# Projections of keys and values merged into the attention steps of the pair of heads before, one layout of the keys, low values taken by VectorE from PSUM

## The chip, the cores and the metric

The kernel runs on the eight cores of one Trainium2 chip. Two cores share a batch entry, and each has half of its 256 latents as queries. The metric is the time on the device in microseconds (us) of the slowest core.

## The reference

The whole is a perceiver layer: cross attention from 256 latents to 4096 context tokens and the latents themselves, then a self attention of the latents, then a mixture of experts. The change lies in the cross attention alone, which is

```python
x = layer_norm(x, ln_m_g, ln_m_b)                      # context, 4096 x 256 per batch entry
lat = layer_norm(latents, ln_l_g, ln_l_b)              # latents, 256 x 256
q = lat @ Wq                                           # 16 heads of 64
kv = jnp.concatenate([x, lat], axis=1) @ Wkv           # 4352 tokens
k, v = jnp.split(kv, 2, axis=-1)
dots = jnp.einsum('bhid,bhjd->bhij', q, k) * scale
attn = jax.nn.softmax(dots, axis=-1)
out = jnp.einsum('bhij,bhjd->bhid', attn, v)
return out @ Wout
```

## The kernel before

The precision of fp32 is kept on 16-bit matmuls by splitting each operand into a high and a low part. A product of two split operands is three matmuls: high by high, high by low, low by high.

The 16 heads go in 8 pairs (`PAIRS`), and the 4352 tokens in 17 slots of 256 (`NS`, `SLOT`). In `main()` of the function `cross_attention` each pair has two phases.

The projection phase (`project_step`, L682) makes for each slot, on TensorE, the keys of two heads (`key_step`, six matmuls of 256 columns), a guess of the scores from the high parts alone (`guess_step`, four matmuls over 64 rows, two heads by two halves of the queries), and the values (`value_step`, twelve matmuls of 128 columns). The guess is there for its maximum: VectorE reduces it for each slot (`max_step`, L543), and the overall maximum of a query (L564, L567) becomes the shift of the softmax. ScalarE copies each key out of PSUM (`key_step`, L389: high parts; L390: an fp32 copy `Kf` of one head), VectorE takes the low part of one head from PSUM (L525) and GpSimd that of the other from the fp32 copy (L292). The high parts of both heads are brought to a second tile `KU` by DMAs on the sync queue (`COPIES`, L259), with a row of constants below them. Values go the same way: ScalarE makes an fp32 copy `Vf` (L409) and the high part (L410), and GpSimd subtracts (L307).

The attention phase (`attend_step`, L724) makes the scores of a slot with eight matmuls of 256 columns: `KS` by `QA` over 128 rows (high and low keys by high queries) and `KU` by `QB` over 65 rows (high keys by low queries, and in the last row the shift). ScalarE takes the exponential (L419), VectorE and GpSimd the low part of the probabilities, five eighths and three eighths of the columns (L551, L316). TensorE multiplies the high probabilities with high and low values (L707, eight matmuls of 129 columns) and the low ones with the high values (L719, eight of 65). At the end of a pair VectorE adds up and divides the output (L577 to L584).

All orders are written out by hand: each engine has its own queue in order of the program, and semaphores stand between them. `start_pair` issues the next pair's query and first key before the last value products of the old pair. Scores, keys, values have two buffers each in PSUM; `psK` also holds the output sums, `acc`.

Of the kernel before, what the change touches and what calls it, by code (L numbers as in the profile page):

```python
# [15 lines left out]
P = 128  # L16
# [48 lines left out]
G_LAG, V_LAG = 1, 4  # L65
LATE_STEPS = [0]
EARLY_V = NS - len(LATE_STEPS)
LATE_V = {s: EARLY_V + i for i, s in enumerate(LATE_STEPS)}


def cross_attention(nc, ins, xs, ident, weights, experts):

    with ExitStack() as ctx:
# [3 lines left out]
        def sem(name):  # L77
# [11 lines left out]
        KS = sb("KS", [P, 2, NTOK], F16)  # L89
        KU = sb("KU", [P, 2, NTOK], F16)  # L90
# [3 lines left out]
                KS[:, :, :].rearrange("p h n -> p (h n)").bitcast(F32)[:, 0:DC * 2 * INNER])]  # L94
# [5 lines left out]
        Kf = sb("Kf", [P, 2, SLOT], F32)  # L100
        Vf = sb("Vf", [P, 2, SLOT], F32)
        QA = sb("QA", [P, 2, NLAT], F16)
        QB = sb("QB", [P, 2, NLAT], F16)
# [15 lines left out]
        tops = sb("tops", [P, 4], F16)  # L119
# [3 lines left out]
        spare = sb("spare", [P, 5], F32)  # L123

        psK = ctx.enter_context(nc.psum_tensor("psK", [P, 2, 512], F32))
        psV = ctx.enter_context(nc.psum_tensor("psV", [P, 2, 512], F32))
        psS = ctx.enter_context(nc.psum_tensor("psS", [P, 2, 1024], F32))
        acc = psK[:, :, :].rearrange("p h (i v) -> p h i v", i=2)

        def k_psum(s):  # L130

            if s == 0:
                return psS[:, 1, 512:512 + SLOT]
            if s < 3:
                return psV[:, s - 1, 0:SLOT]
            return psK[:, s % 2, 0:SLOT]

        psT = (psV, psK)
# [25 lines left out]
        k_lo2 = sem("k_lo2")  # L164
        k_copied = sem("k_copied")
# [9 lines left out]
        row_ready2 = sem("row_ready2")  # L175
# [47 lines left out]
        AHEAD = 1  # L223
        COPIES = [(0, 1), *((s, 4) for s in range(1, NS, 4))]
        K_COPIED = 16 * 2 * len(COPIES)
# [11 lines left out]
        def _(sp):  # L237
# [16 lines left out]
            for p in range(PAIRS):  # L254
                for first, count in COPIES:
                    cols = slice(first * SLOT, (first + count) * SLOT)
                    sp.wait_ge(k_hi, p * NS + first + count)
                    for h in range(2):
                        sp.dma_start(KU[0:64, h, cols], KS[64 * h:64 * h + 64, h, cols]).then_inc(k_copied, 16)  # L259

        @block.gpsimd
        def _(pool):
            nc.gpsimd.memset(spare[:, 0:1], 0.0).then_inc(v_lo, AHEAD)
            nc.gpsimd.memset(spare[:, 1:2], 0.0).then_inc(rest_pool, AHEAD)
            nc.gpsimd.memset(spare[:, 4:5], 0.0).then_inc(k_lo2, AHEAD)
# [9 lines left out]
            nc.gpsimd.memset(KU[64:65, :, :], ROW_UP).then_inc(consts, 1)  # L275
            pool.wait_ge(consts, 5)
# [12 lines left out]
            def key_step(at, s):  # L289
                cols = slice(s * SLOT, (s + 1) * SLOT)  # L290
                pool.wait_ge(k_hi, at + s + 1)
                nc.gpsimd.tensor_tensor(KS[0:64, 1, cols], Kf[64:128, s % 2, :], KS[64:128, 1, cols],  # L292
                                        ALU.subtract).then_inc(k_lo2, 1)

            def main():
                pool.wait_ge(xt_lo, len(POOL_LO))
                key_step(0, 0)
                for p in range(PAIRS):  # L300
                    at = p * NS

                    def value_step(s, buf, keys):
                        tiles = ds(s * 4, 4)
                        pool.wait_ge(v_hi, at + s + 1)
                        pool.wait_ge(k_lo2, at + keys + AHEAD)
                        nc.gpsimd.tensor_tensor(vflat[:, tiles, XDH + 1:VW],  # L307
                                                Vf[:, buf, :].rearrange("p (t d) -> p t d", d=XDH),
                                                vflat[:, tiles, 0:XDH], ALU.subtract).then_inc(v_lo, 1)

                    def prob_step(s, buf):
                        pool.wait_ge(probs, at + s + 1)
                        if s >= 2:
                            pool.wait_ge(pv, at + s - 1)
                        hi = PR[:, buf, :].bitcast(BF16)[:, 2 * CUT + 1::2]
                        nc.gpsimd.tensor_tensor(PL[:, buf, CUT:], PR[:, buf, CUT:], hi,  # L316
                                                ALU.subtract).then_inc(rest_pool, 1)

                    for s in range(1, NS):
                        if s > V_LAG:  # L320
                            pool.wait_ge(v_lo, at + s - V_LAG + AHEAD)
                        key_step(at, s)
                        if s >= V_LAG:
                            value_step(s - V_LAG, (s - V_LAG) % 2, s + 1)
                    for s in range(NS - V_LAG, EARLY_V):
                        value_step(s, s % 2, NS)
                    for s in range(NS):
                        prob_step(s, s % 2)
                        if s in LATE_V:
                            value_step(LATE_V[s], LATE_V[s] % 2, NS)  # L330
                    pool.wait_ge(rest_pool, at + NS + AHEAD)
                    if p + 1 < PAIRS:
                        key_step(at + NS, 0)
# [1232 lines left out]
```

## Time and profile before

| | before |
|---|---|
| median of 3 runs | 675.61 us (674.78 to 675.74) |
| profiled execution, span | 674.2 us |
| spans of the eight cores | 669.8 to 674.2 us |
| TensorE busy | 576.3 us, 85% |
| VectorE busy | 488.2 us, 72% |
| ScalarE busy | 471.5 us, 70% |
| GpSimd busy | 468.6 us, 70% |

The profile is of one execution, on its slowest core. The engines are named PE (TensorE matmuls), PEld (its weight loads, which lie beside matmuls), DVE (VectorE), ACT (ScalarE), POOL (GpSimd) and SP (the sync queue). A busy PE isn't PE at its peak, since matmuls are pipelined and each lasts longer than the distance to the next. L525 is line 525 of the kernel. A timeline row gives start and duration in us, the engine, its line, the operation, the tile written and those read, the shapes, how many instructions are merged in the row, and in brackets the idle time of the engine before it and who ended it.

### The profile page before, as it was taken

To read this page: it belongs to the slowest core of one execution; us is meant where nothing else is said; L and a number is where in the kernel's file an instruction comes from. 1 tells how busy PE (TensorE), PEld (TensorE's weight loads), DVE (VectorE), ACT (ScalarE), POOL (GpSimd) and SP (SyncE) were. 2 spreads that over 40 slices of the span, in tenths; PEclk is the share of its full clock that TensorE was granted. 3 is DMA by queue.
4 is the path that set the end of the run, shared out by engine and by line. 5 is a ranking of instruction groups with operands and counts; after the bars stand their busy time and mean duration, and the time that the engine had idled before them with its cause. 6 is when DMAs were issued, how large, how long until landed. Compare 5 with 4: busy or idle time off the path is not lost. (4 is left out here: it accounts for less than half of the span.)

```text
span 674.2 us, 17635 instructions; the slowest of 8 cores (669.8 to 674.2 us)
## 1 busy us (share of the span) xinstructions
PE 576.3 (85%) x6906; PEld 454.3 (67%) x6906; DVE 488.2 (72%) x746; ACT 471.5 (70%) x1003; POOL 468.6 (70%) x488
## 2 busy tenths in 40 slices
PE   0045999999999999999999999999999997695887
PEld 0034678777967886797789679877967885463454
DVE  3699885697589659767965995697589652665985
ACT  3475786697679668866976886787679673364773
POOL 6627569777967886696779678767967881341695
PEclk9996899999999999999999999999999997655899
DMA  7941910011001001100100020011001000970000
GB/s 195 324 73 54 255 43 2 6 40 26 3 20 34 17 3 35 33 2 19 36 18 2 20 49 2 6 32 34 2 21 33 18 2 1 278 237 1 0 1 8
DMA packets 25874, 33.54 MB, mean 50 GB/s; under 512 B 3904, under 2 KB 20672, under 8 KB 25024
## 3 DMA queue, kind: packets, MB, share of 16 engines
q1 hardware_dynamic: 25792, 32.41, 18.0%
q8 instruction: 55, 0.90, 0.6%
q14 instruction: 27, 0.22, 0.1%
HBM read 23.36 MB, written 0.13 MB: 35 GB/s over the span
## 5 line engine op out<-in xcount | busy, mean ns | idle before, releaser
L316 POOL TENSOR_TENSOR PL<-PR 128x384 f16<-128x384 f32 x136 | 196.5, 1451 | 12.5 <-ACT PR L419 2.0
L551 DVE TENSOR_TENSOR PL<-PR 128x640 f16<-128x640 f32 x136 | 120.9, 893 | 101.3 <-ACT PR L419 101.3
L419 ACT ACTIVATE PR<-psS 128x1024 f32<-128x1024 f32 x136 | 139.6, 1026 | 64.4 <-PE psS L696 55.9
L543 DVE TENSOR_REDUCE maxes<-psS 128x4 f32<-128x1024 f32 x136 | 165.8, 1224 | 4.0
L292 POOL TENSOR_TENSOR KS<-Kf,KS 64x256 f16<-64x256 f32 x136 | 91.5, 673 | 62.2 <-ACT Kf L390 62.1
L307 POOL TENSOR_TENSOR VP<-Vf,VP 128x256 f16<-128x256 f32 x136 | 89.0, 654 | 37.9 <-ACT VP L410 24.0
L389 ACT ACTIVATE KS<-psK 64x256 f16<-64x256 f32 x224 | 84.8, 379 | 10.7 <-PE psK L609 9.4
L707 PE MATMUL psK<-VP,PR 128*128 128x129 f16 x1088 | 84.6, 220 | 1.7 <-ACT PR L419 1.7
L696 PE MATMUL psS<-QA,KS 128*128 128x256 f16 x544 | 81.9, 273 | 2.2 <-DVE KS L525 2.2
L696 PE MATMUL psS<-QB,KU 65*128 65x256 f16 x544 | 80.6, 272 | 0.0
L707 PEld LDWEIGHTS psK<-VP,PR 128*128 128x128 bf16 x1088 | 71.2, 98 | 7.9 <-POOL VP L307 2.9
L609 PE MATMUL psV<-Wqkv_hi,XT_hi 128*128 128x128 f16 x544 | 76.1, 221 | 0.0
L609 PE MATMUL psV<-Wqkv_hi,XT_lo 128*128 128x128 f16 x544 | 74.8, 219 | 0.0
L609 PE MATMUL psV<-Wqkv_lo,XT_hi 128*128 128x128 f16 x544 | 74.8, 219 | 0.0
L409 ACT ACTIVATE Vf<-psV 128x256 f32<-128x256 f32 x136 | 52.5, 386 | 26.0 <-PE psV L609 20.1
L678 PE MATMUL psS<-KS,QA 64*128 64x256 f16 x544 | 54.0, 277 | 14.7 <-DVE maxes L543 9.4
L696 PEld LDWEIGHTS psS<-QB,KU 65*128 65x128 f16 x544 | 52.5, 97 | 6.6
L719 PE MATMUL psK<-VP,PL 128*128 128x65 f16 x1088 | 55.5, 194 | 1.4 <-POOL PL L316 1.2
L609 PEld LDWEIGHTS psV<-Wqkv_hi,XT_hi 128*128 128x128 f16 x544 | 37.7, 98 | 24.9 <-ACT VP L410 18.5
L410 ACT ACTIVATE VP<-psV 128x256 f16<-128x256 f32 x136 | 52.4, 385 | 0.0
L525 DVE SCALAR_TENSOR_TENSOR KS<-psK,KS 64x256 f16<-64x256 f32 x112 | 46.8, 418 | 4.8 <-ACT Kf L390 0.3
L696 PEld LDWEIGHTS psS<-QA,KS 128*128 128x128 f16 x544 | 44.0, 98 | 7.8 <-DVE KS L525 3.5
(258 smaller groups left out, 1055.4 us busy)
## 6 DMA issues: line engine op xcount, KB each, us to landing
W_late<-in_experts SPq DMA_DIRECT2D x11, 768.0 KB, 12.2
KU<-KS SPq DMA_DIRECT2D x64, 128.0 KB, 2.3
W_early<-in_experts SPq DMA_DIRECT2D x6, 768.0 KB, 13.4
W_early<-in_ctx SPq DMA_DIRECT2D x4, 1024.0 KB, 20.5
KS<-in_L_xattn_Wkv SPq DMA_DIRECT2D x1, 2048.0 KB, 14.6
OT<-in_L_xattn_Wq SPq DMA_DIRECT2D x1, 1024.0 KB, 8.0
Wout<-in_L_xattn_Wout SPq DMA_DIRECT2D x1, 1024.0 KB, 27.1
KU<-KS SPq DMA_DIRECT2D x16, 32.0 KB, 1.9
```

The lines of the kernel that those rows point to most:

```text
L292: nc.gpsimd.tensor_tensor(KS[0:64, 1, cols], Kf[64:128, s % 2, :], KS[64:128, 1, cols], ALU.subtract).then_inc(k_lo2, 1)
L307: nc.gpsimd.tensor_tensor(vflat[:, tiles, XDH + 1:VW], Vf[:, buf, :].rearrange("p (t d) -> p t d", d=XDH), vflat[:, tiles, 0:XDH], ALU.sub ...
L316: nc.gpsimd.tensor_tensor(PL[:, buf, CUT:], PR[:, buf, CUT:], hi, ALU.subtract).then_inc(rest_pool, 1)
L389: nc.scalar.activation(KS[rows, h, s * SLOT:(s + 1) * SLOT], k[rows, :], ACT.Copy, scale=KV_DOWN)
L419: nc.scalar.activation(PR[:, buf, :], psS[:, buf, :], ACT.Exp, scale=S_SCALE).then_inc(probs, 1)
L543: nc.vector.tensor_reduce(maxes[:, ds(s, 1), :], psS[:, buf, :].rearrange("p (u n) -> p u n", u=4), AX.X, ALU.max).then_inc(guess_read, 1)
L551: nc.vector.tensor_tensor(PL[:, buf, 0:CUT], PR[:, buf, 0:CUT], hi, ALU.subtract).then_inc(rest_dve, 1)
L609: last = nc.tensor.matmul(out, w, m, start=(i == 0), stop=(i == len(pairs) - 1))
L678: last = nc.tensor.matmul(psS[:, buf, u * SLOT:(u + 1) * SLOT], QA[rows, h, i * P:(i + 1) * P], KS[rows, h, ds(s * SLOT, SLOT)], start=Tru ...
L696: last = nc.tensor.matmul(out, k, q, start=(part == 0 and t == 0), stop=(part == 1), skip_group_check=True)
L707: nc.tensor.matmul(acc[:, h, i, 0:VW], hi[:, 2 * a + 1:2 * (a + P):2], vflat[:, ds(s * 4 + t * 2 + h, 1), :], start=s < 1 and t == 0 and i ...
L719: last = nc.tensor.matmul(acc[:, h, i, 0:XDH + 1], PL[:, buf, a:a + P], vflat[:, ds(s * 4 + t * 2 + h, 1), 0:XDH + 1], start=False, stop=F ...
```

## The change

The two phases of a pair no longer stand one behind the other. There are nine stages (`STAGES`) of 17 steps. A step of stage j makes key, guess and value of pair j and scores, exponential and value products of pair j - 1. The first stage has projections alone, the last has attention alone.

- Order on TensorE in a middle step: guess of the slot before, scores of this slot, shift, key, high and low value products of the slot before, value of two slots before. At the first step of a stage the overall maximum is turned, the next query is made, and the shift waits for both.
- Keys and queries have one layout: `KT` and `QT`, both heads in the two halves of the partitions, high and low part side by side. Scores are twelve matmuls over 64 rows, the two heads by turns, in place of four over 128 and four over 65. The shift is added by two more of 512 columns over 64 rows (`ones` by `QR`). The tile `KU` and its DMAs are gone.
- ScalarE copies a key or a value once, as its high part. VectorE takes both low parts from PSUM. The fp32 copies are gone, and GpSimd keeps the low probabilities alone.
- PSUM: the output sums have two banks of their own; key and value products have one buffer each, but for the first stage, where they have two; guess and scores have one each, but for the first and the last stage.

```diff
+            def query_step(p):
+                act.wait_ge(q_proj, p + 1)
+                nc.scalar.activation(QT[:, p % 2, 0, :], psS[:, 1, 0:NLAT], ACT.Copy, scale=KV_DOWN).then_inc(q_hi, 1)
+            def key_step(n):
+                act.wait_ge(k_proj, n + 1)
+                s = n % NS
+                nc.scalar.activation(KT[:, 0, s * SLOT:(s + 1) * SLOT], k_psum(n), ACT.Copy,
+                                     scale=KV_DOWN).then_inc(k_hi, 1)
...
+            def value_step(n):
+                tiles = ds(n % NS * 4, 4)
+                dve.wait_ge(v_hi, n + 1)
+                nc.vector.scalar_tensor_tensor(vflat[:, tiles, XDH + 1:VW],
+                                               v_psum(n).rearrange("p (t d) -> p t d", d=XDH), KV_DOWN,
+                                               vflat[:, tiles, 0:XDH], ALU.mult, ALU.subtract).then_inc(v_lo, 1)
...
             def main():
...
+                for j in range(STAGES):
                     for s in range(NS):
...
+                        n = j * NS + s
+                        if s == 0 and j == 0:
+                            query_step(0)
+                        if n > 0 and n <= PAIRS * NS:
+                            max_step(n - 1)
+                        if s == 0 and j > 0:
+                            value_step(n - 2)
+                            top_step(j - 1)
+                            value_step(n - 1)
+                            if j >= 2:
+                                heads_step(j - 2)
+                            if j < PAIRS:
+                                query_step(j)
+                        if j > 0:
+                            prob_step(n - NS)
+                        if j < PAIRS:
+                            key_step(n)
+                            if s >= V_LAG:
+                                value_step(n - V_LAG)
...
+                def key_step(n):
+                    p, s = divmod(n, NS)
...
+                    if n < NS:
+                        if n >= 2:
+                            pe.wait_ge(k_lo, n - 1)
+                    else:
+                        pe.wait_ge(k_lo, n)
+                        if s == 0:
+                            pe.wait_ge(row_ready, p)
+                    project(k_psum(n), p * P + INNER, slice(s * SLOT, (s + 1) * SLOT)).then_inc(k_proj, 1)
...
+                    for k, q in TERMS:
+                        for t in range(2):
+                            for h in range(2):
+                                rows = slice(64 * h, 64 * h + 64)
+                                nc.tensor.matmul(psS[:, score_buf(m), h * 512 + t * NLAT:h * 512 + (t + 1) * NLAT],
+                                                 KT[rows, k, ds(s * SLOT + t * P, P)], QT[rows, p % 2, q, :],
+                                                 start=(k == 0 and q == 0 and t == 0), stop=False, skip_group_check=True)
+
+                def score_shift(m):
+
+                    for h in range(2):
+                        rows = slice(64 * h, 64 * h + 64)
+                        last = nc.tensor.matmul(psS[:, score_buf(m), h * 512:(h + 1) * 512], ones[rows, :],
+                                                QR[rows, :].unsqueeze(1).broadcast_to([64, 2, NLAT]),
+                                                start=False, stop=True, skip_group_check=True)
+                    last.then_inc(scores, 1)
...
+                for j in range(1, STAGES):
+                    for s in range(NS):
+                        n = j * NS + s
+                        m = n - NS
+                        if s == 0:
+                            guess_step(n - 1)
+                            value_step(n - 2)
+                            score_main(m)
+                            if j > 1:
+                                pv_high(m - 1)
+                                pv_low(m - 1)
+                            shift_rows(j - 1)
+                            value_step(n - 1)
+                            if j < PAIRS:
+                                query_step(j)
+                            pe.wait_ge(row_ready, j)
+                            score_shift(m)
+                            if j < PAIRS:
+                                key_step(n)
+                            continue
+                        if j < PAIRS:
+                            guess_step(n - 1)
+                            score_main(m)
+                            score_shift(m)
+                            key_step(n)
+                            pv_high(m - 1)
+                            pv_low(m - 1)
+                            if s >= V_LAG:
+                                value_step(n - V_LAG)
```

## Rows read from the trace of the kernel before

**Rows 1.** The page, 40 equal slices: TensorE's granted clock in tenths.

```profile
PEclk9996899999999999999999999999999997655899
```

**Rows 2.** Table by stretches: busy us of PE, PEld, DVE, ACT, POOL; clock; DMA.

```profile
100.00:300.00 200.00, 193.51 (x2630) 159.15 (x2627) 148.33 (x194) 152.85 (x331) 156.44 (x166) 1.00 0.08 19
...
309.45:370.37 60.92, 58.84 (x799) 47.91 (x796) 46.23 (x61) 46.98 (x106) 47.03 (x52) 1.00 0.09 21
```

**Rows 3.** Timeline of one attention step and the start of the next.

```profile
301.56 0.60 PE L696 MATMUL psS<-QA,KS 128*128 128x256 f16 x4
...
302.44 0.62 PE L707 MATMUL psK<-VP,PR 128*128 128x129 f16 x8
302.64 1.02 ACT L419 ACTIVATE PR<-psS 128x1024 f32<-128x1024 f32 x1 [0.55 <-PE psS L696]
...
302.89 0.41 PE L719 MATMUL psK<-VP,PL 128*128 128x65 f16 x8
303.14 0.60 PE L696 MATMUL psS<-QA,KS 128*128 128x256 f16 x4
```

**Rows 4.** Timeline of one projection step: first key, guess, first value, next key.

```profile
266.43 0.38 PE L609 MATMUL psK<-XT_hi,Wqkv_hi 128*128 128x256 f16 x2
...
267.18 0.39 PE L678 MATMUL psS<-KS,QA 64*128 64x256 f16 x4
...
267.51 0.29 PE L609 MATMUL psV<-Wqkv_hi,XT_hi 128*128 128x128 f16 x2
...
268.19 0.38 PE L609 MATMUL psK<-XT_hi,Wqkv_hi 128*128 128x256 f16 x2
```

**Rows 5.** Timeline near the start of a pair: VectorE's output, a waiting guess.

```profile
312.75 0.42 DVE L577 COPY o_sum<-psK 128x256 f32<-128x256 f32 x1
...
313.67 0.42 DVE L584 TENSOR_TENSOR O<-o_sum,r 128x256 f32<-128x256 f32 x1
...
315.85 0.39 PE L678 MATMUL psS<-KS,QA 64*128 64x256 f16 x4 [0.80 <-DVE maxes L543]
```

**Rows 6.** Timeline from the projections to the attention of a pair.

```profile
338.51 2.36 DVE L543 TENSOR_REDUCE maxes<-psS 128x4 f32<-128x1024 f32 x2
...
340.89 0.42 DVE L525 SCALAR_TENSOR_TENSOR KS<-psK,KS 64x256 f16<-64x256 f32 x1
...
341.34 1.22 DVE L543 TENSOR_REDUCE maxes<-psS 128x4 f32<-128x1024 f32 x1
341.37 0.61 PE L696 MATMUL psS<-QA,KS 128*128 128x256 f16 x4 [0.27 <-DVE KS L525]
...
342.91 0.17 DVE L567 TENSOR_SCALAR tops<-mx 128x4 f16<-128x4 f32 x1
```

**Rows 7.** Groups of instructions: count, busy us, mean ns of one, idle before.

```profile
L316 POOL TENSOR_TENSOR PL<-PR 128x384 f16<-128x384 f32 x136 | 196.5, 1451 | 12.5 <-ACT PR L419 2.0
L551 DVE TENSOR_TENSOR PL<-PR 128x640 f16<-128x640 f32 x136 | 120.9, 893 | 101.3 <-ACT PR L419 101.3
...
L307 POOL TENSOR_TENSOR VP<-Vf,VP 128x256 f16<-128x256 f32 x136 | 89.0, 654 | 37.9 <-ACT VP L410 24.0
...
L410 ACT ACTIVATE VP<-psV 128x256 f16<-128x256 f32 x136 | 52.4, 385 | 0.0
```

**Rows 8.** Timeline of the start: VectorE's first main step, two guesses.

```profile
66.65 0.84 DVE L531 SCALAR_TENSOR_TENSOR QB<-psS,QA 64x256 f16<-64x256 f32 x2
...
68.09 0.61 PE L678 MATMUL psS<-KS,QA 64*128 64x256 f16 x4 [3.64 <-DVE QA L533]
...
73.69 0.39 PE L678 MATMUL psS<-KS,QA 64*128 64x256 f16 x4
```

**Rows 9.** Timeline of the last pair's end on TensorE.

```profile
552.40 0.62 PE L707 MATMUL psK<-VP,PR 128*128 128x129 f16 x8
...
555.31 0.40 PE L719 MATMUL psK<-VP,PL 128*128 128x65 f16 x8 [0.71 <-POOL PL L316]
```

**Rows 10.** Groups of instructions: weight loads of the guess.

```profile
L678 PEld LDWEIGHTS psS<-KS,QA 64*128 64x128 f16 x544 | 16.0, 94 | 44.4 <-DVE maxes L543 21.3 <-issue 19.2 <-DVE QA L533 3.9
```

More of the change, by code:

```diff
@@ L60, in mean_and_rstd @@
     link(nc.vector.tensor_tensor(rstd, rstd, work[1], ALU.mult))
[L65 to L68, printed above, removed]
+STAGES = PAIRS + 1
+V_LAG = 2
 def cross_attention(nc, ins, xs, ident, weights, experts):
@@ L274, in _ @@
             pool.wait_ge(consts, 4)
-            nc.gpsimd.memset(KU[64:65, :, :], ROW_UP).then_inc(consts, 1)
-            pool.wait_ge(consts, 5)
+            nc.gpsimd.memset(tops[:, :, :], 0.0).then_inc(consts, 1)
+            nc.gpsimd.memset(ones[:, :], 0.0).then_inc(consts, 1)
+            pool.wait_ge(consts, 6)
+            for row in (0, 64):
+                nc.gpsimd.memset(ones[row:row + 1, :], ROW_UP).then_inc(consts, 1)
+            pool.wait_ge(consts, 8)
             def prep():
@@ new lines, in value_step @@
+                def value_step(n):
+                    p, s = divmod(n, NS)
+                    if n < NS:
+                        if n >= 2:
+                            pe.wait_ge(v_lo, n - 1)
+                    else:
+                        pe.wait_ge(v_lo, n)
+                    out = v_psum(n)
+                    for t in range(2):
+                        last = product(out[:, t * P:(t + 1) * P],
+                                       [(XT[x][:, c, ds(s * SLOT + t * P, P)], W[w][:, c, ds(p * P + 2 * INNER, P)])
+                                        for w, x in TERMS for c in range(DC)])
+                    last.then_inc(v_proj, 1)
@@ new lines, in guess_step @@
+                def guess_step(n):
+                    p, s = divmod(n, NS)
+                    if s == 0:
+                        pe.wait_ge(q_lo, p + 1)
+                    if n >= NS:
+                        pe.wait_ge(guess_read, n)
+                    elif n >= 2:
+                        pe.wait_ge(guess_read, n - 1)
+                    pe.wait_ge(k_hi, n + 1)
+                    for i in range(IH):
+                        for h in range(2):
+                            u = h * IH + i
+                            rows = slice(64 * h, 64 * h + 64)
+                            last = nc.tensor.matmul(psS[:, guess_buf(n), u * SLOT:(u + 1) * SLOT],
+                                                    QT[rows, p % 2, 0, i * P:(i + 1) * P],
+                                                    KT[rows, 0, ds(s * SLOT, SLOT)], start=True, stop=True)
+                    last.then_inc(guess, 1)
@@ new lines, in pv_low @@
+                def pv_low(m):
+                    s = m % NS
+                    pe.wait_ge(rest_dve, m + 1)
+                    pe.wait_ge(rest_pool, m + 1)
+                    for h in range(2):
+                        for t in range(2):
+                            for i in range(IH):
+                                a = h * 512 + t * NLAT + i * P
+                                last = nc.tensor.matmul(acc[:, h, i, 0:XDH + 1], PL[:, m % 2, a:a + P],
+                                                        vflat[:, ds(s * 4 + t * 2 + h, 1), 0:XDH + 1],
+                                                        start=False, stop=False, skip_group_check=True)
+                    last.then_inc(pv, 1)
@@ L797, in _ @@
             pe.wait_ge(w_lo, len(W_PIECES))
[L798 removed]
+            pe.wait_ge(consts, 8)
             main()
```

456 lines of the change are left out of this document (157 added, 299 removed).

## Prediction

> **What bounds the kernel now.** I first read the clock that TensorE is granted, in the page's forty slices [rows 1]: from about 75 to 555 us it is full, its upper level of 2.4 GHz. The table by stretches [rows 2] says how full each engine is over 200 us in the middle: TensorE 193.5, VectorE 148.3, ScalarE 152.9, GpSimd 156.4. So the question is what one step costs TensorE, and how long it waits at the seams between pairs of heads.
>
> The timeline of one attention step [rows 3] has no hole on TensorE: scores 301.56 to 302.44 (0.88 for eight matmuls of 256 columns, 0.11 each), high values 0.45, low values 0.25, next step at 303.14. The step is 1.58. GpSimd's low part takes 1.45 [rows 7] and is nearly as full. The timeline of a projection step [rows 4] gives key 0.75, guess 0.33, value 0.68, together 1.76. The 0.75 holds six slots of 0.11 and about 0.10 before the guess; the guess is four matmuls over 64 rows each. Four together take 0.39 [rows 4], where four full-height ones of the same 256 columns take 0.60 [rows 3], two slots more: so the two heads run side by side, two slots for four matmuls. Another 0.10 lies behind them. These 0.10 are a drain each time TensorE goes between 64-row and full-height matmuls.
>
> Now a whole pair, from one query product to the next: 309.45 to 370.37, 60.92 [rows 2]. Seventeen steps of 1.76 and 1.58 are 56.8, the query product 0.66, the four row matmuls about 0.3: 57.8. The other 3.1 us are seams: a guess near the pair's start waits 0.80 for VectorE [rows 5], and there are more such holes around it and ahead of the first high values.
>
> **The change, part by part.** The steady merged step. Key, value, guess and both value products are the same matmuls. The scores change: before, four over 128 rows and four over 65, eight slots, 0.88. After, twelve over 64 rows, two heads side by side, thus six slots of 0.11 = 0.66, and the shift: two of 512 columns side by side, one slot of twice the length, 0.22. Sum 0.88: nothing won, nothing lost. Guess, scores and shift stand together, so a step still has two drains. Merged step 1.76 + 1.58 - 0.88 + 0.88 = 3.34. The trace has no run of more than two 64-row slots at full clock. Bounds: 0.11 per slot (what full-height slots do in a row [rows 3]) and 0.12 (the second slot of a guess). I take 0.11, since the first slot after a drain is 0.12 in full-height runs too: four matmuls at 341.37 last 0.61 where four others last 0.60 [rows 3, 6]. By 0.12 a step costs 0.08 more.
>
> Does anything hold TensorE in that step? I let one step run from the start of its guess, with the durations of [rows 3, 6, 7]. Guess 0.10 to 0.33, scores to 0.99, shift to 1.21, key 1.31 to 1.97, high values to 2.42, low to 2.67, value to 3.34. A result is there about 0.16 after its last slot, and the next engine starts 0.04 later [rows 3]. ScalarE: exponential 1.41 to 2.44, key copy to 2.83, value copy 3.54 to 3.93. VectorE: the low probabilities 2.47 to 3.36, low key to 3.8, low value 3.96 to 4.38, and the next maximum, ready at 3.87, 4.38 to 5.6. Of 3.34 us VectorE works 1.22 + 0.89 + 0.42 + 0.42 = 2.95. GpSimd works 1.45. The copies of ScalarE are taken at what the present copy of 128x256 values takes, 0.39. The low value on VectorE is new; the nearest rows are the low key's 0.42, the same length in half the partitions, and the 0.65 that GpSimd takes for it now, and I take 0.42, the engine's own. TensorE asks for each of them later: the key's buffer (now one for all steps) at 4.65, free at 3.8; the value's at 6.0, free at 4.38; GpSimd's low probabilities, ready at 3.9, at 5.8. The narrowest cover is 0.85 us at the key's buffer. It goes if VectorE's four steps come that much later.
>
> Removed at no gain in time: the fp32 copies of ScalarE and one of its two key copies in each step, GpSimd's low part of a key and of the values (0.65 [rows 7]), VectorE's copy of the query, the DMAs of the keys to a second layout on the sync queue, and a GpSimd memset while the weights load. All this lies beside TensorE's work, which has no hole in either step; what it frees are engines that don't bound. The cover is the 1.58 and 1.76 of TensorE itself; ScalarE keeps 1.02 + 0.39 + 0.39 = 1.8 of 3.34.
>
> The seam, seven times. I count from the end of a steady step. The guess runs. The value product of slot 15 waits for the single buffer: result 0.16, copy 0.42 later, low value 0.45 more, 0.08 back: TensorE starts it at 1.12, having been free at 0.43. It ends at 1.79; scores to 2.54, high and low to 3.35 (another pair of drains). VectorE has taken the last maximum by 2.3, this value by 2.8, and the overall maximum and its scaling by 3.34 (from 342.56 to 343.08, 0.52 [rows 6]). Row matmuls 3.42 to 3.53, value of slot 16 to 4.2, query to 4.86. ScalarE copies the shift by 4.15. Shift 4.96 to 5.18, key to 5.93. The first guess of the next pair needs the low query. VectorE takes low value 16 to 5.2, then the old pair's output, 1.34 for four operations [rows 5], then the low query: 6.9. TensorE waits from 6.0 to 7.0. Then two steps are a little late, and the first of them has no value product; the third ends at 12.8. With fourteen steps of 3.34 a stage is 59.6 against 60.92: 1.3 won, seven times less a small gain of 0.2 in the first (no old output).
>
> The start. VectorE is through with the preparation at 66.65 [rows 8], and that does not move. The query must now wait until ScalarE has taken all transposes out of PSUM; VectorE needs their last result for its own last preparation step, so this can't be later than 66.65. Until about 73.4 TensorE ran at its lower level (four guess matmuls last 0.61 at 68.09 and 0.39 at 73.69 [rows 8]). A first-stage step at half clock is 3.3 long, so only two are done by then, and the third maximum starts at 74.1. From there the buffers are double and either TensorE at 1.76 or VectorE decides: maximum, low key and low value. Two maxima in a row take 2.36, so the second starts 0.08 before the end of the first, whereas from a low key to a maximum it is 0.45, 0.03 more than the key's 0.42 [rows 6]. The bounds are (1.22 + 0.42 + 0.42) less 0.24, 1.82, and plus 0.09, 2.15 a step. I take 1.82: what all today's 0.03 cases have in common is an operand that begins at another partition, and the new ones all begin at partition 0. Fourteen steps bring the last maximum to 99.6 and the seam's start to 98.5. By 2.15 it is 4.6 us later.
>
> The Trainium skill, page "VectorE: DVE Perf Modes", section "Two Vector instructions with no wait between them", says an instruction is held until all earlier ones have finished where its operands begin in another quadrant of partitions than the last ones did, else it may start earlier. By that the step is 1.82, and the trace agrees with 0.08 of overlap for two maxima and none from low key to maximum.
>
> The end. The last stage has no projections, and two score buffers: scores 0.66, shift 0.22, two drains 0.20, values 0.45 and 0.25: 1.78 a step against 1.58, since a step with both heights now drains twice. Seam 6.66 (the first high values wait until VectorE has read the sums of the pair before), fifteen steps 26.7, and from the last shift to the last low values about 3.1, as now from 552.40 to 555.55 [rows 9]; less the tail of the last step counted twice, 35.8.
>
> The sum: 98.5 + 59.4 + 6 x 59.6 + 35.8 = 551.3, against 555.55 now. Before 61 us and behind 555 us nothing changes. 4.2 us less. The profiled span is 674.2 and the median of the runs 675.61, 1.4 more; taken off the median, 671.4.
>
> **The rivals.** A, slower: 64-row slots go at 0.12 in long runs. Eight slots by 17 by 8 steps by 0.01 are 10.9 us: 682.3. It decides from 0.114 a slot on. For it speaks the guess's own 0.12, against it the full-height run. Chance 0.12.
>
> B: VectorE becomes the bound of the merged step. If the low value takes GpSimd's 0.65, its work is 3.18, and with 0.4 us of waiting for ScalarE 3.6 a step: 119 steps by 0.25 is 30 us, 701. Against it: every such form on VectorE takes 0.42. Chance 0.07.
>
> C: the seams cost 1 us more each, since a long chain over three engines stands there, each hand-over reckoned at its shortest: 8 us, 679. Chance 0.10.
>
> D, faster: the two waits of the seam (0.7 and 1.0) mostly vanish, because VectorE is ahead of my reckoning: 12 us, 659 to 665. Chance 0.13.
>
> E: weight loads of 64-row matmuls aren't hidden behind matmuls on the same rows. A load lasts 94 ns [rows 10]; seven slots more a step by 0.09 by 136 are 86 us: 757. Against it: the second pair of a guess starts 0.12 after the first and not 0.2. Chance 0.02.
>
> The Trainium skill, page "TensorE: Matmul & The Clock Gate", section "Part 3: Packing small matmuls — row/col tiling", says that a weight load overlaps a running matmul only when their row groups differ. That is rival E; the trace contradicts it so far, for runs of two.
>
> **How the numbers follow.** The forecast itself has 0.56; its own range is 667 to 676, of which about a fifth lies within 0.2% of now. 0.2%, 1.35 us, is what a measurement of this kernel can tell from no change. Faster: 0.44 of the forecast and D, 0.57. Same: 0.12. Slower: A, B, C and E, 0.31. The range takes in A and C and the upper part of D and leaves out B, E and the rest: 660 to 684.
>
> **What would show it.** Right: merged steps of 3.34 with no hole on TensorE; 64-row slots of 0.11 with both heads starting together; a seam-to-seam time near 59.6 with waits of 0.7 for a low value and about 1 us for the low query; first stage ending near 98.5; last stage steps of 1.78; the last low values at about 551. Wrong: scores longer than 0.66 (A, E), TensorE waiting for a low key in every step (B), larger idle times ahead of the guesses of each pair's first slots (C), a first-stage step of 2.1 on VectorE, or a clock below full.

## The result and the profile after

The changed kernel takes 670.75 us (median of 4 runs, 669.97 to 671.11), the kernel before 675.56 beside it: ratio 0.993, 95% interval 0.9916 to 0.9944. Forecast were 671.4, range 660 to 684. The profiled execution took 670.57 us with a span of 668.8 on its slowest core (666.0 to 668.8 over the eight).

The page of the changed kernel, busy times:

```profile
PE 574.7 (86%) x7706; PEld 451.0 (67%) x7706; DVE 505.4 (76%) x857; ACT 333.2 (50%) x587; POOL 275.4 (41%) x216
```

ScalarE lost 138 us and GpSimd 193 us of work, VectorE gained 17, and TensorE has 1.6 less than it had. Between the second and the eighth query product the changed kernel takes 358.1 us (100.55 to 458.68) and the kernel before 365.5 (126.72 to 492.19), 7.3 less. Before and behind that, up to the last low values, it takes 2.0 more (192.1 for 190.1): the first and the last stage, in which one phase stands alone, lie there. The time is set by TensorE and by its holes at the seams. First the steady step, in the timeline of the changed kernel, as in [rows 3] and [rows 4] (idle time before and its releaser in brackets):

```profile
269.90 0.39 PE L569 MATMUL psK<-XT_hi,Wqkv_hi 128*128 128x256 f16 x2
...
271.07 0.83 DVE L508 TENSOR_TENSOR PL<-PR 128x640 f16<-128x640 f32 x1 [0.28 <-ACT PR L365]
...
271.81 0.42 DVE L479 SCALAR_TENSOR_TENSOR KT<-psK,KT 128x256 f16<-128x256 f32 x1
...
272.04 0.39 PE L638 MATMUL psS<-KT,QT 64*128 64x256 f16 x4
...
272.27 0.82 PE L659 MATMUL psS<-QT,KT 64*128 64x256 f16 x12
272.56 0.42 DVE L485 SCALAR_TENSOR_TENSOR VP<-psV,VP 128x256 f16<-128x256 f32 x1 [0.33 <-ACT VP L356]
272.90 1.21 DVE L491 TENSOR_REDUCE maxes<-psS 128x4 f32<-128x1024 f32 x1
272.92 0.38 PE L667 MATMUL psS<-QR,ones 64*128 64x512 f16 x2
273.23 0.39 PE L569 MATMUL psK<-XT_hi,Wqkv_hi 128*128 128x256 f16 x2
```

Key to key 3.33 us, no hole on TensorE. The twelve score matmuls stand from 272.27 to 272.92, 0.65 for six slots of TensorE's time (a slot is the 0.11 of a matmul of 256 columns), two heads side by side. VectorE waits 0.28 and 0.33 for ScalarE and is busy otherwise.

Then the seam, four pairs in (same view):

```profile
275.37 0.39 PE L638 MATMUL psS<-KT,QT 64*128 64x256 f16 x4
...
276.37 0.28 PE L569 MATMUL psV<-Wqkv_hi,XT_hi 128*128 128x128 f16 x2 [0.61 <-DVE VP L485]
...
281.69 0.83 POOL L287 TENSOR_TENSOR PL<-PR 128x384 f16<-128x384 f32 x1 [5.78 <-ACT PR L365]
281.94 1.25 DVE L508 TENSOR_TENSOR PL<-PR 128x640 f16<-128x640 f32 x1
282.08 0.39 PE L638 MATMUL psS<-KT,QT 64*128 64x256 f16 x4 [0.78 <-DVE QT L473]
...
283.58 0.39 PE L569 MATMUL psK<-XT_hi,Wqkv_hi 128*128 128x256 f16 x2 [0.24 <-DVE KT L479]
...
284.49 0.83 POOL L287 TENSOR_TENSOR PL<-PR 128x384 f16<-128x384 f32 x1 [1.98 <-ACT PR L365]
284.58 1.42 DVE L508 TENSOR_TENSOR PL<-PR 128x640 f16<-128x640 f32 x1
...
286.39 0.39 PE L569 MATMUL psK<-XT_hi,Wqkv_hi 128*128 128x256 f16 x2
```

TensorE waits 0.61 for a low value, 0.78 for the low query, 0.24 for a low key. The third is not in the forecast as a wait of its own. In front of it VectorE's low probabilities last 1.25 us where 0.83 is usual. One step later they last 1.42, and the key behind them starts 0.46 after its shift (285.93 to 286.39) and not 0.31 as in the steady step. Both times GpSimd had started its own part first, and that one then took 0.83 and not its usual 1.47. By tile, over the whole changed kernel (minimum, median, maximum in ns):

```profile
L508 DVE TENSOR_TENSOR PL<-PR x136: 810/825/1443, 102.8 to 548.3; 128x640 f16<-128x640 f32 x136
L287 POOL TENSOR_TENSOR PL<-PR x136: 826/1466/1468, 102.8 to 548.4; 128x384 f16<-128x384 f32 x136
```

VectorE starts first in 121 of these pairs (mean 0.83 and, on GpSimd, 1.47) and GpSimd in 15 (1.31 and 0.83). Whoever starts first has its own time, and the other waits out most of that time. The pair is through 1.5 us after its first start in these cases, by the rows 281.69 to 283.19, 284.49 to 286.00 and, in the steady step, 271.07 to 272.59 (GpSimd 0.05 behind VectorE, 1.47 long). In the kernel before, VectorE started first in all 136. The Trainium skill, page "SBUF — State Buffer", section "Who interferes with whom", says that a VectorE instruction with two inputs in SBUF contends with a GpSimd instruction that reads SBUF. The trace agrees with that rule: both operations are of that kind, and VectorE's 0.83 becomes 1.25 and 1.42.

One stage, from one query product to the next (table by stretches: busy us of PE, PEld, DVE, ACT, POOL; clock), answering to the pair of 60.92 in [rows 2]. All stages but the first merged one (59.33) are this long, to 0.01, on all eight cores:

```profile
279.40:339.17 59.77, 58.06 (x896) 47.37 (x894) 48.86 (x75) 29.50 (x53) 23.64 (x17) 1.00 0.01 2
```

The start of the changed kernel, with a guess at the lower level of the clock and one at the upper, as in [rows 8]; below it one first-stage step on VectorE:

```profile
65.86 0.41 DVE L473 SCALAR_TENSOR_TENSOR QT<-psS,QT 128x256 f16<-128x256 f32 x1
...
68.80 0.61 PE L638 MATMUL psS<-KT,QT 64*128 64x256 f16 x4 [0.48 <-ACT KT L351]
...
71.79 0.39 PE L638 MATMUL psS<-KT,QT 64*128 64x256 f16 x4
...
92.39 1.21 DVE L491 TENSOR_REDUCE maxes<-psS 128x4 f32<-128x1024 f32 x1
...
93.52 0.41 DVE L479 SCALAR_TENSOR_TENSOR KT<-psK,KT 128x256 f16<-128x256 f32 x1
93.85 0.41 DVE L485 SCALAR_TENSOR_TENSOR VP<-psV,VP 128x256 f16<-128x256 f32 x1
94.18 1.21 DVE L491 TENSOR_REDUCE maxes<-psS 128x4 f32<-128x1024 f32 x1
```

And the last stage: a step of 1.78 (526.53 to 528.31), and the last low values, as in [rows 9]. The eight low-value matmuls stand within 0.24, so the last one's slot ends at 550.2:

```profile
526.53 0.83 PE L659 MATMUL psS<-QT,KT 64*128 64x256 f16 x12
...
528.31 0.83 PE L659 MATMUL psS<-QT,KT 64*128 64x256 f16 x12
...
549.98 0.40 PE L702 MATMUL psA<-VP,PL 128*128 128x65 f16 x8 [0.92 <-POOL PL L287]
```

### The profile page after: what moved, and what is told of

It reads as the page before. It is cut to its first block and busy times, and to the rows that moved or that the text cites. A ratio compares the mean times of both kernels' runs of the same rounds, so it can differ in the third digit from the quotient of the medians.

```text
span 668.8 us, 18297 instructions; the slowest of 8 cores (666.0 to 668.8 us)
## 1 busy us (share of the span) xinstructions
PE 574.7 (86%) x7706; PEld 451.0 (67%) x7706; DVE 505.4 (76%) x857; ACT 333.2 (50%) x587; POOL 275.4 (41%) x216
## 5 line engine op out<-in xcount | busy, mean ns | idle before, releaser
L659 PE MATMUL psS<-QT,KT 64*128 64x256 f16 x1632 | 111.5, 269 | 0.0
L485 DVE SCALAR_TENSOR_TENSOR VP<-psV,VP 128x256 f16<-128x256 f32 x128 | 54.2, 424 | 50.2 <-ACT VP L356 50.2
L689 PE MATMUL psA<-VP,PR 128*128 128x129 f16 x1088 | 84.6, 220 | 0.6 <-DVE o_sum L516 0.6
L659 PEld LDWEIGHTS psS<-QT,KT 64*128 64x128 f16 x1632 | 77.7, 94 | 10.7
L689 PEld LDWEIGHTS psA<-VP,PR 128*128 128x128 bf16 x1088 | 71.2, 98 | 9.8 <-issue 6.2
L638 PE MATMUL psS<-KT,QT 64*128 64x256 f16 x544 | 53.7, 276 | 7.1 <-DVE QT L473 5.8
L702 PE MATMUL psA<-VP,PL 128*128 128x65 f16 x1088 | 55.6, 194 | 1.1 <-POOL PL L287 1.1
L479 DVE SCALAR_TENSOR_TENSOR KT<-psK,KT 128x256 f16<-128x256 f32 x128 | 53.3, 416 | 0.6 <-ACT KT L351 0.6
L569 PE MATMUL psK<-XT_hi,Wqkv_hi 128*128 128x256 f16 x256 | 50.7, 280 | 1.9 <-DVE KT L479 1.4
L667 PE MATMUL psS<-QR,ones 64*128 64x512 f16 x272 | 51.7, 377 | 0.0
```

The source lines that it names most:

```text
L479: nc.vector.scalar_tensor_tensor(KT[:, 1, cols], k_psum(n), KV_DOWN, KT[:, 0, cols], ALU.mult, ALU.subtract).then_inc(k_lo, 1)
L485: nc.vector.scalar_tensor_tensor(vflat[:, tiles, XDH + 1:VW], v_psum(n).rearrange("p (t d) -> p t d", d=XDH), KV_DOWN, vflat[:, tiles, 0:X ...
L569: last = nc.tensor.matmul(out, w, m, start=(i == 0), stop=(i == len(pairs) - 1))
L638: last = nc.tensor.matmul(psS[:, guess_buf(n), u * SLOT:(u + 1) * SLOT], QT[rows, p % 2, 0, i * P:(i + 1) * P], KT[rows, 0, ds(s * SLOT, S ...
L659: nc.tensor.matmul(psS[:, score_buf(m), h * 512 + t * NLAT:h * 512 + (t + 1) * NLAT], KT[rows, k, ds(s * SLOT + t * P, P)], QT[rows, p % 2 ...
L667: last = nc.tensor.matmul(psS[:, score_buf(m), h * 512:(h + 1) * 512], ones[rows, :], QR[rows, :].unsqueeze(1).broadcast_to([64, 2, NLAT]) ...
```

## The experiments

Every ratio is to the kernel before on the same chip. "Stage" is from one query product to the next in the middle of the run, "guess to guess" from the last guess of a pair to the first of the next. A stage hardly differs between cores: in each profile nearly all stages of all cores, the first merged one left out, lie within 0.04 of the value given, the rest within 0.08. The runs scatter more, since their time also holds the start and the end.

| kernel | ratio, 95% interval | stage | guess to guess |
|---|---|---|---|
| kernel before | 1 | 60.92 | |
| changed kernel | 0.993 (0.9916 to 0.9944) | 59.76 | 6.72 |
| low values back on GpSimd | 0.9885 (0.9855 to 0.9915) | 59.15 | 6.48 |
| before, low values on VectorE | 1.0527 (1.0505 to 1.0548) | 65.40 | |
| heads one behind the other | 1.036 (1.033 to 1.039) | 63.37 | |
| one score term less | 0.9543 (0.9517 to 0.9569) | 56.43 | |
| output after the query | 0.9957 (0.9942 to 0.9971) | 59.95 | 6.66 |
| seam reordered | 0.9804 (0.9791 to 0.9817) | 58.47 | 5.80 |
| seam reordered, values on GpSimd | 0.9778 (0.9763 to 0.9793) | 58.48 | 5.80 |
| GpSimd behind VectorE | 0.9904 (0.9889 to 0.992) | 59.40 | 6.72 |

**Who makes the low values.** The changed kernel with that one part undone (the core of the edit; with the buffer free after ScalarE's two copies, TensorE waits for those and no longer for the low values):

```diff
+                if n >= 2:
+                    act.wait_ge(v_lo, n - 1)
+                nc.scalar.activation(Vf[:, n % 2, :], v_psum(n), ACT.Copy, scale=KV_DOWN)
...
-                nc.vector.scalar_tensor_tensor(vflat[:, tiles, XDH + 1:VW],
-                                               v_psum(n).rearrange("p (t d) -> p t d", d=XDH), KV_DOWN,
-                                               vflat[:, tiles, 0:XDH], ALU.mult, ALU.subtract).then_inc(v_lo, 1)
+                nc.gpsimd.tensor_tensor(vflat[:, tiles, XDH + 1:VW],
+                                        Vf[:, n % 2, :].rearrange("p (t d) -> p t d", d=XDH),
+                                        vflat[:, tiles, 0:XDH], ALU.subtract).then_inc(v_lo, 1)
```

> The merged kernel with one part of the change undone: ScalarE copies the values to fp32 again and GpSimd takes their low part. Theory (TensorE's own work sets the merged step, and what VectorE gained or lost there costs nothing): the step stays at 3.33 us; at the seam the single value buffer is free after two copies, 0.39 + 0.28, in place of a copy and a low part, and VectorE comes to the low query 0.3 us earlier, but the first guess then waits for the key's copy, so 0.1 to 0.3 a stage; the first stage goes from VectorE's 1.79 to TensorE's 1.76, 0.5 in all. 668 to 671 us, the same or 0.3% faster. Rival (low values from PSUM on VectorE are a part of the gain): GpSimd's reads collide with VectorE's, low probabilities come late, 674 us or more.

It is faster than the changed kernel, 0.9885 against 0.993, with intervals that just do not touch. The steady step stays at 3.33, so there VectorE's 0.42 is hidden, as expected. At the seam it isn't, and by more than the 0.1 to 0.3 a stage that was expected. Its timeline there:

```profile
280.06 0.83 DVE L517 TENSOR_TENSOR PL<-PR 128x640 f16<-128x640 f32 x1 [0.54 <-ACT PR L381]
280.11 1.47 POOL L288 TENSOR_TENSOR PL<-PR 128x384 f16<-128x384 f32 x1 [0.69 <-ACT PR L381]
280.45 0.39 PE L643 MATMUL psS<-KT,QT 64*128 64x256 f16 x4 [0.72 <-ACT KT L364]
```

VectorE is early, starts the low probabilities 0.05 before GpSimd and needs 0.83. The first guess now waits for ScalarE's key copy and no longer for the low query, and the wait for the low key is gone. 0.6 us a stage come back. The rival's collisions did not come: GpSimd starts first once in 136 pairs.

**The low values alone, without the merge.** The kernel before with its low values by VectorE (the core of the edit; the value buffers are now free only when VectorE is through with them):

```diff
-                        nc.gpsimd.tensor_tensor(vflat[:, tiles, XDH + 1:VW],
-                                                Vf[:, buf, :].rearrange("p (t d) -> p t d", d=XDH),
-                                                vflat[:, tiles, 0:XDH], ALU.subtract).then_inc(v_lo, 1)
+                        nc.vector.scalar_tensor_tensor(vflat[:, tiles, XDH + 1:VW],
+                                                       psV[:, buf, 0:SLOT].rearrange("p (t d) -> p t d", d=XDH), KV_DOWN,
+                                                       vflat[:, tiles, 0:XDH], ALU.mult, ALU.subtract).then_inc(v_lo, 1)
```

> The kernel before with only one part of the change: VectorE takes the low part of the values from PSUM, no fp32 copy, and GpSimd keeps its low keys. Theory (in the unmerged kernel the projection steps leave VectorE no room): VectorE's work in a projection step goes from 1.70 to 2.1 us, over TensorE's 1.76, so about 0.35 x 14 x 8 = 39 us more: 705 to 720 us. Rival (the part is free or a gain by itself, ScalarE and GpSimd being relieved): 672 to 677 us.

It costs 5.3%. VectorE's timeline in the projections of this kernel:

```profile
270.65 1.21 DVE L532 TENSOR_REDUCE maxes<-psS 128x4 f32<-128x1024 f32 x1
271.89 0.42 DVE L507 SCALAR_TENSOR_TENSOR KS<-psK,KS 64x256 f16<-64x256 f32 x1
...
272.34 0.42 DVE L526 SCALAR_TENSOR_TENSOR VP<-psV,VP 128x256 f16<-128x256 f32 x1
272.69 1.22 DVE L532 TENSOR_REDUCE maxes<-psS 128x4 f32<-128x1024 f32 x1
```

A step is 2.04 (270.65 to 272.69), VectorE's, where TensorE's 1.76 [rows 4] was the bound: 16 such steps by 0.28 are the 4.5 that a pair grew by (65.40 for 60.92). With the two single edits the four corners are: unmerged 1 and 1.0527, merged 0.9885 and 0.993. The rest of the change is worth 1.2% with GpSimd's values and 5.7% with VectorE's. So the whole gain is that of the rest: the merge together with the layout of keys, the low keys on VectorE and the new buffers, which no run takes apart. Given these, the low values on VectorE only cost.

**Two heads side by side.** The changed kernel with the order of the twelve score matmuls turned:

```diff
-                    for k, q in TERMS:
-                        for t in range(2):
-                            for h in range(2):
+                    for h in range(2):
+                        for k, q in TERMS:
+                            for t in range(2):
```

> The merged kernel with the twelve 64-row score matmuls of a step in another order: six of one head, then six of the other, in place of by turns. Theory (what makes twelve matmuls cost six slots is that two heads in different rows stand next to each other in the queue): almost twelve slots, 0.55 to 0.66 us more a step, 136 steps, 745 to 760 us, and scores of a step take about 1.4 us. Rival (TensorE lets the second head's matmuls overtake): 671 us.

Neither number held: 0.21 us more a step (63.37 less 59.76, over 17) and not 0.55 to 0.66, or none. The rival's mechanism, the second head overtaking, is the one that the trace shows, but it isn't free. Its timeline:

```profile
276.06 0.83 PE L659 MATMUL psS<-QT,KT 64*128 64x256 f16 x10
...
276.71 0.38 PE L667 MATMUL psS<-QR,ones 64*128 64x512 f16 x1
276.73 0.38 PE L659 MATMUL psS<-QT,KT 64*128 64x256 f16 x2
276.95 0.38 PE L667 MATMUL psS<-QR,ones 64*128 64x512 f16 x1
```

A shift, which in the program stands behind all twelve, starts at 276.71, before the last two score matmuls. Taken one by one, the first score matmul of the second stream starts at 276.284, before the fourth of the first stream at 276.385. The records don't name the rows; but two on the same rows never stand closer than 0.11, so I read these as two streams. Matmuls on the other 64 rows thus pass those in front of them in the queue, after two slots of delay (0.23 behind the first, at 276.06); both streams then run at 0.11 a slot, and only that delay is left over at the end. Why the second stream starts two slots late no run shows. The Trainium skill, page "TensorE: Matmul & The Clock Gate", section "Part 3: Packing small matmuls — row/col tiling", says that matmuls start in program order. The trace disagrees for two row groups.

**The price of a slot.** The changed kernel with one of three score terms left out (low keys by high queries or its mirror, so its output lacks that term):

```diff
-                    for k, q in TERMS:
+                    for k, q in TERMS[0:2]:
```

> The merged kernel without the third term of the scores (low keys by high queries): four matmuls, two slots, 0.22 us less for TensorE in each of 136 steps; this leaves out part of the computation. Theory (TensorE bounds the merged step): step 3.11 us, 30 us less in all, 641 us. Rival (VectorE's 2.95 us of work and its waits for ScalarE stand right behind): step 3.2 or more, 650 to 660 us.

From guess to guess:

```profile
255.20 0.39 PE L638 MATMUL psS<-KT,QT 64*128 64x256 f16 x4
...
258.31 0.39 PE L638 MATMUL psS<-KT,QT 64*128 64x256 f16 x4
```

A step is 3.11, as the theory had it, 0.22 less for two slots of two matmuls. TensorE sets the steady step, and 0.11 is what a slot costs there. A stage is shorter by 3.33 and not 17 by 0.22 = 3.74: 0.4 of it is lost, and since a steady step gives its 0.22 in full, it is lost at the seam. By the ratios the kernel is 26 us faster than the changed one, not 30.

**The output behind the query.** The changed kernel with one call moved on VectorE:

```diff
-                            if j >= 2:
-                                heads_step(j - 2)
                             if j < PAIRS:
                                 query_step(j)
+                            if j >= 2:
+                                heads_step(j - 2)
```

> The changed kernel with one call of VectorE moved: at a seam the low part of the new query comes before the output of the old pair (four operations, 1.34 us) and not behind it. In the changed kernel the first guess of a pair waits 0.78 us for that low query. Theory: the low query is only the last of two late things; right behind it the guess would wait for the copy of the new key by ScalarE (key product ended at 5.86 us from the seam's start, result and copy 0.6 more, against the guess's start at 6.8), so the guess starts at about 6.6, 0.15 earlier, and seven seams bring 1 us at most: 669.5 to 670.7. Rival: the low query alone is the wait, the guess starts right behind the key at 6.0, 0.8 us earlier in six seams: 665 to 666.

By the ratios it is slower, 0.9957 against 0.993, which neither had; the intervals just touch, but the longer stage is there on all eight cores. Timeline of its seam:

```profile
279.46 0.43 DVE L473 SCALAR_TENSOR_TENSOR QT<-psS,QT 128x256 f16<-128x256 f32 x1 [0.23 <-ACT QT L346]
...
280.48 0.83 POOL L287 TENSOR_TENSOR PL<-PR 128x384 f16<-128x384 f32 x1 [5.78 <-ACT PR L365]
280.71 0.87 DVE L520 TENSOR_TENSOR O<-o_sum,r 128x256 f32<-128x256 f32 x1
280.82 0.39 PE L638 MATMUL psS<-KT,QT 64*128 64x256 f16 x4 [0.72 <-ACT KT L351]
...
282.71 0.39 PE L569 MATMUL psK<-XT_hi,Wqkv_hi 128*128 128x256 f16 x2 [0.63 <-DVE KT L479]
```

The low query comes early, and the guess waits for the key copy instead, as the theory says: it starts 0.06 sooner. But VectorE idles 0.23 for the query's high part, and its last output operation, now under GpSimd's, lasts 0.87 for 0.42. All that stands behind it is later, and the wait for the low key grows from 0.24 to 0.63: a stage is 0.19 longer.

**GpSimd held back.** The changed kernel with one wait more:

```diff
                 pool.wait_ge(probs, m + 1)
+                if m % NS < 2:
+                    pool.wait_ge(rest_dve, m + 1)
```

> The changed kernel with one wait more: in the first two steps of a pair GpSimd takes its low probabilities only after VectorE is through with its own. In the changed kernel GpSimd starts first in these steps at most seams (15 times in all), and VectorE's part then lasts 1.31 us in place of 0.83. Theory: that is what makes the third step late; with VectorE alone its two parts last 0.83, the low key comes 0.5 to 0.6 us earlier, and TensorE's wait for it (0.24) goes: 0.24 to 0.5 us a stage, 667.5 to 669.3. Rival: VectorE has slack there and the guess's wait for the low query sets the seam whatever the low probabilities last: 670.2 to 671.

```profile
280.50 0.81 DVE L510 TENSOR_TENSOR PL<-PR 128x640 f16<-128x640 f32 x1
280.64 0.39 PE L640 MATMUL psS<-KT,QT 64*128 64x256 f16 x4 [0.78 <-DVE QT L475]
...
281.45 0.83 POOL L289 TENSOR_TENSOR PL<-PR 128x384 f16<-128x384 f32 x1 [6.99 <-DVE PL L510]
...
281.84 0.39 PE L571 MATMUL psK<-XT_hi,Wqkv_hi 128*128 128x256 f16 x2
```

The theory held. In this seam's timeline the low probabilities last 0.81, the wait for the low key is gone, and the wait for the low query stays at 0.78. GpSimd's part, alone, takes 0.83. The two steps behind the first guess take 2.75 and 3.33, where the changed kernel has 2.96 and 3.48. A stage is 59.40: 0.36 less, by a wait more. That is the price of the two collisions, and it is more than half of what the low values cost on VectorE (0.6); the rest is the first guess, 0.24 later there than with GpSimd's values (6.72 against 6.48). The intervals of this run and of the changed kernel overlap, so in the runs the gain isn't separated; the stages show it, on all eight cores of both profiles.

**The seam in another order.** TensorE makes score, old value products, value of slot 15, query, then sums of the rows, shift, key, value of slot 16. The other engines follow, with the old pair's output behind the low query (only TensorE's part of the edit is shown):

```diff
                             guess_step(n - 1)
-                            value_step(n - 2)
                             score_main(m)
                             if j > 1:
                                 pv_high(m - 1)
                                 pv_low(m - 1)
-                            shift_rows(j - 1)
-                            value_step(n - 1)
+                            value_step(n - 2)
                             if j < PAIRS:
                                 query_step(j)
+                            shift_rows(j - 1)
                             pe.wait_ge(row_ready, j)
                             score_shift(m)
                             if j < PAIRS:
                                 key_step(n)
+                            value_step(n - 1)
```

> The changed kernel with the seam in another order and the same work: TensorE makes guess, scores, old high and low value products, value of slot 15, query, then the sums of the rows, shift, key and value of slot 16; VectorE and ScalarE follow that order, the output of the old pair behind the low query. The two value products that wait for a buffer, and their copies, then lie beside other work. Theory: the seam's price is the chain VectorE's last maximum, overall maximum, low values, low query; with the low values moved out of it the first guess starts at about 5.8 us from the seam's start in place of 6.8, and the third step ends 1.1 us earlier; seven seams bring 8 us: 662 to 664. Rival: the chain only finds another last link (the sums of the rows or the copy of the new key), and the same 6.8 us stay: 669 to 671.

0.9804, in the run 662.19 us, 8.5 us below the changed kernel by the ratios. The theory held. The seam's timeline:

```profile
277.28 0.39 PE L671 MATMUL psS<-QR,ones 64*128 64x512 f16 x2 [0.63 <-ACT QR L378]
...
278.77 0.83 DVE L510 TENSOR_TENSOR PL<-PR 128x640 f16<-128x640 f32 x1
278.81 1.47 POOL L287 TENSOR_TENSOR PL<-PR 128x384 f16<-128x384 f32 x1 [4.91 <-ACT PR L365]
...
279.15 0.40 PE L642 MATMUL psS<-KT,QT 64*128 64x256 f16 x4
```

Three waits (0.61, 0.78, 0.24) are gone, and one of 0.63, for the turned maximum, is new. The first guess comes 0.92 earlier, VectorE gets to the low probabilities before GpSimd, and a stage is 58.47 (six times 1.29 and 0.85 in the first make 8.6).

**Both.** The reordered seam with the low values of the first experiment:

> The reordered seam of the run beside it, and the low values given back to GpSimd from an fp32 copy by ScalarE (two copies of a value by ScalarE, as before the change). With the seam as changed, that gave 0.6 us a stage. Theory: the two gains relieve VectorE at different places (the seam's chain, and the low probabilities of the first two steps, where GpSimd got ahead of VectorE), so they add: 8 us and about 4 us, 658 to 660. Rival: both relieve the same chain, and the reordered seam has already taken VectorE off it, so this run equals the reordered one to 0.5 us; with ScalarE fuller it could even be 1 us slower.

The rival held in the stages, and the theory's 4 us did not come: 58.48 against 58.47 (table by stretches, the kernel with the reordered seam first, this one second), though VectorE has 5.7 us less work in each.

```profile
217.25:275.72 58.47, 57.77 (x895) 47.81 (x893) 48.16 (x76) 29.34 (x53) 24.91 (x17) 1.00 0.01 2
```
```profile
215.59:274.07 58.48, 57.78 (x896) 47.82 (x894) 42.45 (x58) 34.02 (x70) 36.01 (x34) 1.00 0.01 2
```

The ratio is still a little lower, 0.9778 to 0.9804, with intervals that touch. The profiled spans differ by 1.0 (660.0 and 661.0), and that comes from before the second query, where the difference is 1.65 (98.64 against 100.29); from the eighth query to the end this kernel takes 0.7 more. A first-stage step on TensorE's 1.76 in place of VectorE's 1.79 gives 0.5. The rest of the 1.65 is mostly that TensorE's clock was full a guess earlier (four guess matmuls 0.39 long from 72.33 on, against 74.83). That moment differs as much between the cores of one profile: over the eight cores the first full-speed guess comes at 65.2 to 72.9 in this kernel and at 65.6 to 74.8 in the one with the reordered seam. What sets it was not tried.

## Why the prediction was right, and where not

The forecast time is 0.65 us off. The steady step held to 0.01 us; the total comes this close partly by luck, since errors of -2.2 and +1.6 cancel in part.

- Steady step: 3.34 forecast, 3.33 measured, twelve score matmuls in 0.65. Choosing 0.11 a slot was right (A needed 0.114), and no weight load shows (E). The run without one term prices a slot at 0.11 directly.
- VectorE in the steady step: 2.95 of 3.34 forecast; it is 2.72 (3.33 less the holes of 0.28 and 0.33), since the probabilities take 0.83 there and operations overlap. The low value lasts 0.42, as taken, so B, which had 0.65 for it, did not come. VectorE did become the bound in the unmerged kernel, at 2.04 a step, though with 0.42 and not 0.65.
- The seam: the first low-value wait ends 1.09 after the seam's start (1.12 forecast), the query starts at 4.12 (4.20), the first guess at 6.8 (7.0), its wait 0.78 (about 1.0). The step that failed is "Then two steps are a little late ... the third ends at 12.8": it ends at 13.16. The low probabilities went in at their usual length, but GpSimd, free for 5.8 us, begins its part while VectorE is still on the low query, the second time on a maximum, and holds VectorE's part 0.4 to 0.6 longer, twice. With GpSimd held back the third step ends at 12.80, the forecast number, though by two small errors: the guess stands 0.2 sooner and the steps behind it take 0.2 more than reckoned. A stage is 59.76 for 59.6, +1.0 in all.
- C and D. C reckoned with one microsecond a seam; the collisions cost 0.36, and in the stage half of that is made up by steps of 3.33 in place of 3.34 and by rounding. D's gain lay in the order of the seam, not in VectorE being early: reordered, the kernel takes 662.
- The start: the seam starts at 96.3, not 98.5. The forecast began with VectorE's end of the preparation, 66.65 "and that does not move"; it was 65.86 on this core, 0.8 earlier. From there to the third maximum it took 6.8 us (to 72.66) and not 7.45, since the clock was full by the guess at 71.79 and not only at 73.4. The step was 1.79 and not 1.82, 0.4 in all, and the overlap of 0.08 is there in all three hand-overs, as the lower bound had it. The last 0.4 is that the seam starts 1.5 ahead of the last maximum (96.28 to 97.77), where the forecast had 1.1. The moment of the full clock isn't fixed, and one core's 73.4 could not settle it: over the eight cores of the changed kernel's profile the first full-speed guess comes at 66.5 to 73.6, in the kernel before at 66.8 to 74.8.
- The last stage: 35.9 for 35.8, its step 1.78. Sum of the errors: -2.2, +1.0, +0.1, so the last low values end at 550.2 for 551.3.
- From the span to the runs: 1.95 us between them now against 1.4 before, 0.5 that the forecast didn't have. With the +1.0 and +0.1 these are the +1.6.

## What to carry to other kernels

In this kernel, merging a phase that fills one engine with a phase that leaves it room brought most where that engine was the bound: 5.7% with VectorE's low values, 1.2% without. When such an engine becomes nearly full, cost the seams by the whole queue behind a late instruction, and look who else is idle and will start first on a shared resource: here an idle helper that starts early costs more than one that starts late. Before tuning what is computed by whom, try the order at the seam: the reordering alone gave nearly twice the change's own gain.

## What was not expected of the hardware

- VectorE and GpSimd with all operands in SBUF don't share evenly: 0.83 and 1.47 us when VectorE starts first, 1.25 or 1.42 and 0.83 when GpSimd does so in the changed kernel's seams. In those rows both are through 1.5 us after the first start; the order only decides who waits. A lead of 0.05 us is enough to keep the 0.83.
- Matmuls on one half of the rows overtake queued matmuls on the other half, here three that stand before them, and a shift two. Issued head by head, the scores cost 0.21 us more than issued by turns, not the 0.55 to 0.66 of one head after the other.
- The moment at which TensorE's clock is full differs by 7 us between the cores of one execution (66.5 to 73.6 in the changed kernel), while a stage in the middle is the same on all of them to 0.01 us. Small changes are better read from the stages than from the total.
